# An FFT-correlation attention with a gated expert FFN: one 128-lag transform rewritten as pairs of half-height matmuls, and the first units reordered

**Trace summary.** The page is one execution under the profiler, slowest core; times in us unless marked ns, Lnnn a source line. Parts: engine busy times, 40 slices in busy tenths (PEclk is TensorE's granted clock), DMA queues, the critical chain, the costliest instruction groups (busy, mean ns, idle before and its releaser), DMA issues.

```text
span 1288.2 us, 24300 instructions
## 1 busy us (share of the span) xinstructions
PE 1222.2 (95%) x6464; PEld 1031.1 (80%) x6464; DVE 993.5 (77%) x3396; ACT 987.9 (77%) x1858; POOL 807.1 (63%) x774
## 2 busy tenths in 40 slices
PE   3449999999999999999999999999999999999997
PEld 2337788888888888888888888888888888888886
DVE  6788877888787788878778887877888787787732
ACT  6878788877878887787888788878878887887720
POOL 2656576676667667666766766676676667666620
PEclk9969999999999999999999999999999999999999
DMA  6321221201111111111111111111111111111010
GB/s 210 104 91 58 66 67 42 66 30 59 65 65 65 41 65 33 56 65 65 65 41 65 37 53 65 65 65 41 65 39 51 65 65 65 41 65 48 11 33 33
DMA packets 29438, 77.04 MB, mean 60 GB/s; under 512 B 4320, under 2 KB 4448, under 8 KB 29408
## 3 DMA queue, kind: packets, MB, share of 16 engines
q1 hardware_dynamic: 29408, 76.69, 17.7%
HBM read 59.90 MB, written 16.78 MB: 60 GB/s over the span
## 4 chain that ended last, share of the span: by engine, by line
PE 89%; DVE 4%; ACT 3%; DMA 1%; issue 1%; SPq 0%; POOL 0%; DVEq 0%; ACTq 0%; POOLq 0%
PE bank L352 27%; PE bank L354 26%; PE bank L353 26%; PE bank L362 4%; PE bank L411 4%; PE bank L430 2%; DVE bt_lo L771 1%; DVE aw_lo L771 1%; DMA res<-a_t 1%; DVE rest L711 0%; DMA res<-x 0%; ACT wo_s L496 0%; ACT qs L496 0%; ACT bank L594 0%; ACT bt_hi L496 0%
## 5 line engine op out<-in xcount | busy, mean ns | idle before, releaser
L352 PE MATMUL bank<-aw_hi,t_hi 128*128 128x288 f32 (+1 forms) x768 | 252.5, 329 | 1.1 <-DVE t_lo L802 1.1
L354 PE MATMUL bank<-aw_hi,t_lo 128*128 128x288 f32 (+1 forms) x768 | 252.7, 329 | 0.0
L353 PE MATMUL bank<-aw_lo,t_hi 128*128 128x288 f32 (+1 forms) x768 | 252.4, 329 | 0.0
L661 POOL TENSOR_TENSOR qs<-qs,ke_i 128x512 f32<-128x512 f32 x64 | 82.6, 1291 | 258.8 <-ACT ke_i L561 258.8
L352 PE MATMUL bank<-bt_hi,t_hi 128*128 128x512 f32 x512 | 202.6, 396 | 1.4 <-DVE t_lo L802 1.1
L353 PE MATMUL bank<-bt_lo,t_hi 128*128 128x512 f32 x512 | 202.5, 395 | 0.0
L354 PE MATMUL bank<-bt_hi,t_lo 128*128 128x512 f32 x512 | 202.4, 395 | 0.0
L352 PEld LDWEIGHTS bank<-aw_hi,t_hi 128*128 128x128 f32 x768 | 144.7, 188 | 14.1 <-issue 1.3
L353 PEld LDWEIGHTS bank<-aw_lo,t_hi 128*128 128x128 f32 x768 | 144.8, 188 | 12.9
L354 PEld LDWEIGHTS bank<-aw_hi,t_lo 128*128 128x128 f32 x768 | 144.8, 188 | 11.5
L496 ACT ACTIVATE ke_r<-bank 64x512 f32<-64x512 f32 x128 | 75.6, 590 | 57.5 <-PE bank L354 56.6
(11 more groups left out here) (113 smaller groups left out, 3481.7 us busy)
## 6 DMA issues: line engine op xcount, KB each, us to landing
xa<-x SPq DMA_DIRECT2D x32, 512.0 KB, 3.3
c<-ctx SPq DMA_DIRECT2D x64, 256.0 KB, 3.5
res<-x SPq DMA_DIRECT2D x32, 512.0 KB, 3.8
out<-y SPq DMA_DIRECT2D x32, 512.0 KB, 2.9
y<-b_t SPq DMA_DIRECT2D x10, 256.0 KB, 3.1
res<-a_t SPq DMA_DIRECT2D x6, 256.0 KB, 4.1
y<-a_t SPq DMA_DIRECT2D x5, 256.0 KB, 3.1
act_in<-a_t SPq DMA_DIRECT2D x5, 256.0 KB, 4.2
```

The costliest lines, as they stand in the source:

```text
L352: nc.tensor.matmul(dst, st[0], mv_[0], start=start, stop=False)
L353: nc.tensor.matmul(dst, st[0], mv_[1], start=False, stop=False)
L354: return nc.tensor.matmul(dst, st[1], mv_[0], start=False, stop=stop)
L661: tt(qs[:, :], qs[:, :], ke_i[:, s, :], ALU.mult).then_inc(q_terms, 1)
```

**Timings so far.**

| what | value |
|---|---|
| median of 3 runs | 1289.72 us (1288.62 to 1290.75) |
| profiled execution | 1290.0 us, span 1288.2 us |
| TensorE (PE) busy | 1222.2 us, 95% |
| VectorE (DVE) busy | 993.5 us, 77% |
| ScalarE (ACT) busy | 987.9 us, 77% |
| GpSimd (POOL) busy | 807.1 us, 63% |
| PE busy from 200 to 600 us | 400.00 of 400 us |
| PE busy from 0 to 100 us, by 20 us | 3.61, 12.30, 7.58, 10.90, 10.31 us |
| DVE busy from 0 to 100 us, by 20 us | 7.93, 15.90, 14.84, 18.73, 15.31 us |

**Computes.**

```
q = layernorm(x); k = v = ctx                # per channel, along the 128 positions:
corr = ifft(fft(q) * conj(fft(k))).real
w, idx = top_k(corr, 9); w = softmax(w)      # 9 delays for every channel
out = sum_i w_i * v[min(idx_i + pos, 127)]
x = x + out
t = layernorm(x); scores = t @ Wr.T          # then the 16 best of 64 experts
G = softmax of the top 16 scores, scattered
x = x + 2 * einsum(einsum(t, A) * G, B)
```

**Patch.** The sums and differences of lags t and t+64 are formed on VectorE (`sa`), the normalisation is applied to them, and the transposed `sa` has the sums in partitions 0 to 63 and the differences in 64 to 127. The transform of each half is a matmul that contracts over 64 partitions, into a bank of its own (`P_WA`, `P_WB`). KO goes into the bank of `P_WB`; it is copied with two half copies into the upper halves of `ke_r` and `ke_i`, where four half copies filled `ko_r` and `ko_i`. The spectra are read out with one copy each, where each had two half copies (that of `P_WB` turns the sign, except in partition 0, which is set to 1). In units 0 to 3 the lags go to another bank (`P_FIRST`), and KE and Q of the next unit wait for less. The first matmuls wait for the first of three groups of constants. In the first rows `stage_hi` and `stage_lo` of a part are issued later, on VectorE behind the selection.

```diff
+            def folded():
+                st = const("fold_fwd")
+                up, down = slice(0, HALF), slice(HALF, L)
+                for n, (a, b) in enumerate(((0, 0), (0, 1), (1, 0))):
+                    first, final = n == 0, n == 2
+                    on_a = nc.tensor.matmul(P_WA[:, :], st[a][up, :], wt_op[b][up, :], start=first, stop=final)
+                    on_b = nc.tensor.matmul(P_WB[:, :], st[a][down, :], wt_op[b][down, :], start=first, stop=final)
+                on_a.then_inc(wa_mm, 1)
+                on_b.then_inc(wb_mm, 1)
...
-            pe.wait_ge(split_ready, len(const_stage))
+            pe.wait_ge(split_ready, 1)
...
             def start_unit(u):
-                after(pe, marked8, u)
-                after(pe, w_exp, u)
+                if isinstance(u, int) and u <= FIRST_UNITS:
+                    after(pe, ke_r_out, u)
+                    after(pe, ke_i_out, u)
+                else:
+                    after(pe, marked8, u)
+                    after(pe, w_exp, u)
...
-                after(pe, top_step, 5 * u - 1)
+                if isinstance(u, int) and u <= FIRST_UNITS:
+                    after(pe, q_swapped, u)
+                    after(pe, zc, u)
+                else:
+                    after(pe, top_step, 5 * u - 1)
...
-                        three(P_WE[:, :], const("even_fwd"), pair(wt_op), True, True).then_inc(we_mm, 1)
-                        three(P_WO[:, :], const("odd_fwd"), pair(wt_op), True, True).then_inc(wo_mm, 1)
+                        folded()
...
-                        swapped(we_s, P_WE).then_inc(we_swapped, 1)
-                        swapped(wo_s, P_WO).then_inc(wo_swapped, 1)
+                        copy(wa[:, :], P_WA[:, :]).then_inc(wa_out, 1)
+                        nc.scalar.activation(wb[:, :], P_WB[:, :], ACT.Identity, bias=wb_bias, scale=wb_scale)\
+                            .then_inc(wb_out, 1)
...
-                        copy(ko_r[0:HALF, :], P_KO[0:HALF, :])
-                        copy(ko_r[HALF:L, :], P_KO[0:HALF, :])
-                        copy(ko_i[0:HALF, :], P_KO[HALF:L, :])
-                        nc.scalar.mul(ko_i[HALF:L, :], P_KO[HALF:L, :], -1.0).then_inc(ko_out, 1)
+                        copy(ke_r[HALF:L, s, :], P_KO[HALF:L, :])
+                        copy(ke_i[HALF:L, s, :], P_KO[0:HALF, :]).then_inc(ko_out, 1)
...
+                tt(sa[:, :, 0:HALF], w[:, :, 0:HALF], w[:, :, HALF:L], ALU.add)
+                tt(sa[:, :, HALF:L], w[:, :, 0:HALF], w[:, :, HALF:L], ALU.subtract)
                 nc.vector.reciprocal(w_inv[:, :], w_sum[:, :]).then_inc(top_step, 1)
-                tt(w[:, :, :], w[:, :, :], w_inv[:, :, None].broadcast_to([L, NT, L]), ALU.mult).then_inc(w_ready, 1)
+                tt(sa[:, :, :], sa[:, :, :], w_inv[:, :, None].broadcast_to([L, NT, L]), ALU.mult).then_inc(w_ready, 1)
```

More of the change, by code:

```diff
@@ L52 @@
 PLAIN = ("ident", "corr_inv")
-SPLIT = ("even_fwd", "even_fwd_v", "odd_fwd", "odd_fwd_v", "even_inv", "odd_inv")
+SPLIT = ("even_fwd", "even_fwd_v", "odd_fwd_v", "fold_fwd", "inv_1", "inv_2")
 def constant_matrices():
@@ L59, in constant_matrices, with spectrum, columns @@
     k = np.arange(1, HALF)
[L60 to L68, removed]
+    alt = 1.0 - 2.0 * (t % 2)
+    turn_e = 2 * np.pi * k / L
+    turn_o = np.pi * (2 * np.arange(HALF) + 1) / L
+    def spectrum(first, at, turn):
+        return np.concatenate([first, np.cos(np.outer(at, turn))], 1), -np.sin(np.outer(at, turn))
+    def columns(re_0, im_0, at):
+        re, im = spectrum(re_0[:, None], at, turn_e)
+        return np.concatenate([re, im_0[:, None], im], 1)
+    even_q = columns(np.zeros(L), alt, t)
+    even_v = columns(np.ones(L), alt, t)
+    even_v[L - 1, 0] += L
+    odd = np.concatenate([np.cos(np.outer(t, turn_o)), -np.sin(np.outer(t, turn_o))], 1)
     odd_v = odd.copy()
     odd_v[L - 1] -= odd.sum(0)
[L71 to L79, removed]
+    lag = np.concatenate([t[:HALF], t[:HALF - 1:-1]])
+    corr = columns(alt / 2, np.zeros(L), t).T * (2.0 / L)
+    h = t[:HALF] + 0.5
+    fold = np.zeros((L, L))
+    fold[:HALF, 1:HALF] = np.cos(np.outer(h, turn_e))
+    fold[:HALF, HALF:] = -np.sin(np.outer(h, turn_o))
+    fold[HALF:, 0] = alt[:HALF]
+    fold[HALF:, 1:HALF] = -np.sin(np.outer(h, turn_e))
+    fold[HALF:, HALF:] = np.cos(np.outer(h, turn_o))
+    at = t - 0.5
+    inv_1 = np.concatenate([alt[None] / 2, np.cos(np.outer(turn_e, at)), np.cos(np.outer(turn_o, at))]) / L
+    inv_2 = np.concatenate([np.full((1, L), 0.5), -np.sin(np.outer(turn_e, at)), np.sin(np.outer(turn_o, at))]) / L
+    return dict(ident=np.eye(L), corr_inv=corr[:, lag], even_fwd=even_q, even_fwd_v=even_v, odd_fwd_v=odd_v,
+                fold_fwd=fold, inv_1=inv_1, inv_2=inv_2)
 def high_part(a):
@@ L94, in constant_arrays @@
         parts += [hi, high_part(m[n] - hi)]
-    sign = np.where(np.arange(L) <= HALF, 1.0, -1.0).astype(np.float32)[:, None]
+    first = np.arange(L) == 0
+    sign = np.stack([np.where(np.arange(L) <= HALF, 1.0, -1.0), np.where(first, 0.0, -1.0), np.where(first, 1.0, 0.0)],
+                    1).astype(np.float32)
     return plain, np.concatenate(parts, 1).astype(np.float32), sign
@@ L117, in build @@
         split = sb("split", [L, 2 * len(SPLIT), L], fp32r)
-        sign = sb("sign", [L, 1])
+        signs = sb("signs", [L, 3])
+        sign, wb_scale, wb_bias = (signs[:, n:n + 1] for n in range(3))
         ident = plain[:, 0, :]
@@ L134, in build @@
         ke_i = sb("ke_i", [L, 2, CH])
-        ko_r = sb("ko_r", [L, CH])
-        ko_i = sb("ko_i", [L, CH])
         rest = sb("rest", [L, NT, L])
         w = sb("w", [L, NT, L])
+        sa = sb("sa", [L, NT, L])
         wt_op = [sb(f"wt_{p}", [L, CH], fp32r) for p in ("hi", "lo")]
[L140 to L145, removed]
+        z1_op = [sb(f"z1_{p}", [L, CH], fp32r) for p in ("hi", "lo")]
+        z2_op = [sb(f"z2_{p}", [L, CH], fp32r) for p in ("hi", "lo")]
+        z1 = sb("z1", [L, CH])
+        wa = sb("wa", [L, CH])
+        z2 = sb("z2", [L, CH])
+        wb = sb("wb", [L, CH])
         res = sb("res", [L, 2, D])
@@ L176, in build @@
         P_T = bank[3:5]
-        P_KO, P_WO = bank[3], bank[4]
-        P_WT = P_WE = bank[5]
+        P_KO = P_WB = bank[3]
+        P_WT = P_WA = bank[5]
         P_Q = bank[6]
@@ L181, in build @@
         P_KE = P_CORR = bank[7]
-        P_EXP = P_Q
+        P_FIRST = bank[1]
+        FIRST_UNITS = 4
         SCORES = GROUPS[2][1] - GROUPS[2][0] - EXPERTS
@@ L233, in build @@
         zeroed = sem("zeroed")
-        q_lo, c_lo, q_terms, e_terms, o_terms = (sem(n) for n in ("q_lo", "c_lo", "q_terms", "e_terms", "o_terms"))
-        ze, zo, ze_lo, zo_lo = (sem(n) for n in ("ze", "zo", "ze_lo", "zo_lo"))
+        q_lo, c_lo, q_terms, z1_terms, z2_terms = (sem(n) for n in ("q_lo", "c_lo", "q_terms", "z1_terms", "z2_terms"))
+        z1_sum, z2_sum, z1_lo, z2_lo = (sem(n) for n in ("z1_sum", "z2_sum", "z1_low", "z2_low"))
         ln1, ln2, rstd1, rstd2 = (sem(n) for n in ("ln1", "ln2", "rstd1", "rstd2"))
@@ L240, in build @@
             sem(n) for n in ("q_out", "q_hi", "c_hi", "wt_hi", "q_swapped", "ke_r_out", "ke_i_out", "ko_out"))
-        t_hi, we_swapped, wo_swapped, ze_hi, zo_hi, w_exp, ln_out, gate_exp = (
-            sem(n) for n in ("t_hi", "we_swapped", "wo_swapped", "ze_hi", "zo_hi", "w_exp", "ln_out", "gate_exp"))
+        t_hi, wa_out, wb_out, z1_hi, z2_hi, w_exp, ln_out, gate_exp = (
+            sem(n) for n in ("t_hi", "wa_out", "wb_out", "z1_high", "z2_high", "w_exp", "ln_out", "gate_exp"))
         split_ready = sem("split_ready")
@@ L252, in build, with first, corr_bank, exp_bank @@
         ln1_step, ln2_step, top_step, gate_step = (sem(n) for n in ("ln1_step", "ln2_step", "top_step", "gate_step"))
-        wt_mm, q_mm, ke_mm, t_mm, we_mm, wo_mm, corr_mm, ko_mm, out_mm, h_mm, y_mm = (
-            sem(n) for n in ("wt_mm", "q_mm", "ke_mm", "t_mm", "we_mm", "wo_mm", "corr_mm", "ko_mm", "out_mm",
+        wt_mm, q_mm, ke_mm, t_mm, wa_mm, wb_mm, corr_mm, ko_mm, out_mm, h_mm, y_mm = (
+            sem(n) for n in ("wt_mm", "q_mm", "ke_mm", "t_mm", "wa_mm", "wb_mm", "corr_mm", "ko_mm", "out_mm",
                              "h_mm", "y_mm"))
+        def first(u):
+            return isinstance(u, int) and u < FIRST_UNITS
+        def corr_bank(u):
+            return P_FIRST if first(u) else P_CORR
+        def exp_bank(u):
+            return P_FIRST if first(u) else P_Q
         def after(eng, s, n):
@@ L310, in _, with load_split @@
             load_c(0, 0)
-            for n, dst in enumerate(const_stage):
-                sp.dma_start(dst, split_c[:, n * CH:(n + 1) * CH]).then_inc(split_in[n], 16)
+            def load_split(n):
+                sp.dma_start(const_stage[n], split_c[:, n * CH:(n + 1) * CH]).then_inc(split_in[n], 16)
+            load_split(0)
+            sp.dma_start(signs[:, :], sign_c).then_inc(const_in, 16)
```

(144 more changed lines are left out.)

13 lines of the change are left out of this document (5 added, 8 removed).

**Predicted.** The prediction took TensorE to bound the kernel apart from the first rows. From 1290 us it took 34 us for the pairs and 11 us at the start, giving 1245 us, range 1227 to 1272.

**After the run.** The edit cost 1.2% of the run time.

The changed kernel takes 1303.67 us (median of 4 runs, 1301.89 to 1305.76) against 1289.17 us before, a ratio of 1.0116 (95% interval 1.0103 to 1.0128): slower, by about 14.5 us or 1.2%. That is clear of the spread of the runs, but under the 2% from which a change counts as slower here, so on that scale the kernel is the same. The profiled execution has a span of 1303.9 us.

The account below looks back on a forecast made before the run.

Parts of the forecast that it names:

- TensorE sets the time: Apart from the first rows, TensorE, busy all 400 us from 200 to 600 us, bounds the time if other engines keep up.
- The pairs run side by side: Transform of w: half-height matmuls on different rows and banks overlap, saving 0.55 us a unit net, about 34 us over 62.
- the price of the mode: Transform of w: entering and leaving half-height mode costs 0.08 us for each of two changes, 0.16 us.
- 0.72 us: Transform of w: saving a unit before mode changes, three slots of 0.24 us going if pairs overlap.
- The additions fit the slack: VectorE before w is ready: 1.37 us of slack, passed by about 0.5 us in odd units if stretched; less expected.
- The way to slower: Pairs not overlapping, both mode changes costing, additions delaying TensorE 0.5 us in 31 odd units: 1304 us; slower 0.07.
- At the start 11 us are gained: Start: waits of 17.2 us on exponentials and 10.4 us on constants shortened, only 11 us counted because VectorE is busy.

Follow-up runs that it names:

- the pairs alone: Kernel before with WE and WO taken in half-height pairs, no sums or differences formed, WO in the bank of KO: 1266.90 us, ratio 0.9829.

**Why the prediction was wrong.**

The kernel became 14.5 us slower (1289.17 to 1303.67 us), where 44 us of gain were forecast. The main cause is the two operations on VectorE that form sums and differences of the weights. They stand between the selection and the transposes for which TensorE waits: left out, they give back 28.9 us (1274.77 us). Most of that, 19.6 us, is lost because GpSimd's operations run beside them. The second cause is the staging of FFN weights, put behind the selections: at its old places the kernel takes 12.1 us less (1291.61 us). Both undone, it takes 1261.85 us.

The account, from the kernel before: the pairs alone -22.3 us; what else the change has (earlier KE and constants, fewer copies) -5.1 us, the difference of 1266.90 and 1261.85 us; the additions +28.9 us; the staging +12.1 us. That sums to +13.6 us; 14.5 were measured. The -5.1 us lie at the start: the fifth of the FFN transposes, of which there are two in each row, start at 167.02 us with both undone and at 173.63 us with the pairs alone, while the rows are alike (36.86 and 36.80 us).

- *TensorE sets the time, and what leaves its queue leaves the time.* True of the kernel before, and of the pairs alone, where TensorE stayed busy in all of 200 to 1000 us. In the changed kernel it no longer held: TensorE was busy 392.45 of 400 us. The condition "as long as the other engines keep up" did not hold, and it was the point to work out.
- *The pairs run side by side and save 0.55 us a unit, 34 us.* The mechanism was right, the size too large. Both matmuls of a pair start at the same time, and the transform fell from 1.46 to 0.90 us (odd units of the kernel with the pairs alone, mean). The mis-sized term is the price of the mode: I took two changes of 0.08 us, the price of passing from the fp32 transposes to the split matmuls. The matmul ahead of the pairs and the one behind them are each 0.10 us longer as well as the first and last pair. What is left of 0.72 us is 0.36 a unit (22.3 us over 62 units), so the changes cost 0.36 and not 0.16. The Trainium skill (TensorEngine Tiling (Array Packing), Key Properties) says that changing the mode drains the engine. The trace agrees that each change costs time, at these prices; that it is a drain, no row shows.
- *The additions fit the slack, "I expect less" than 0.5 us in odd units, and they stood in the sum as nothing.* This is the step that failed, and the one that turned the sign: a wait of TensorE was put at nothing, although the stretched scaling of the kernel before pointed to 0.5 us. In odd units of the changed kernel GpSimd's subtractions run beside them; the second addition took 1.51 us and the scaling 1.58 us, against 0.42 and 0.69 us in even units with GpSimd idle. From first addition to scaled weights it is 3.79 us in odd units; before, the scaling took 1.84 us, with 1.37 us of slack behind it. TensorE's last Q matmul was followed by the transposes 0.61 us too late on average in odd units. With GpSimd's subtractions cut to 8 of 512 columns, the additions kept, the chain was 1.82 us and the kernel 19.6 us faster (1284.04 us). The Trainium skill (SBUF — State Buffer, SBUF: two separate sides) says that a VectorE operation with two operands in SBUF and a GpSimd operation that reads SBUF exclude each other for a whole instruction. The trace agrees: the second addition ended 0.29 us after the GpSimd operation beside it, and where the scaling started 0.12 us ahead of GpSimd, without the additions, it took 0.72 us and GpSimd's operation 1.74.
- *The way to slower had the additions make TensorE wait 0.5 us in 31 odd units.* The wait at the transposes was near that, 0.61 us, but the price of the additions is larger: the rows without them took 36.85 us and with them 37.78, 0.93 us a row. Beside those 0.61 us, about 0.2 us a row go ahead of the transform, where TensorE waits for low parts that VectorE makes late, and about 0.1 us around the transposes elsewhere, in even units above all. VectorE itself waits 49.7 us for the residual's load from 200 to 1200 us. Those waits come with the additions: without them there are none, and with GpSimd's operations cut they are 1.3 us.
- *At the start 11 us are gained.* The waits on the exponentials and the constants did go. But the later staging had no term in the sum: VectorE made four low parts of weights ahead of the product for which TensorE waits (36.6 to 41.1 us), buffers came free later (a load waits for the low part made from the buffer's last content), and ScalarE stood 4.5 us at loads with the copy of the transposed weights behind them. The first FFN row started 8.3 us later than before (104.19 against 95.87 us). With the staging at its old places it started at 94.31 us, no earlier than with the pairs alone (94.31), and at 91.07 when the additions are gone too. Freed of both, the new order of the first units is 6.6 us ahead by the fifth transposes (167.02 against 173.63 us with the pairs alone), where 11 were counted. I counted two waits by their length; behind them others came up: with the old places TensorE waited 11.9 us for the folded weights and 9.3 us for that product from 0 to 160 us.
- *The way to slower, 1304 us.* That its time is nearly the measured one is chance, for it is made of other parts: it took the pairs as not overlapping, which they do, put the additions at 15 us where they cost 28.9, and left out the staging. It is no explanation of the result.

**What to carry to other kernels.**

When work leaves a saturated engine, redo the slack of every chain that feeds it, with the work that the change adds to that chain, at the durations that it has beside its worst neighbour and not at those of an operation alone. An addition on VectorE with both operands in SBUF, 0.42 us by itself, took 1.51 us here beside GpSimd: look in the trace at what GpSimd does in that very interval, and which of the two starts first. And staging work moved out of the way of one chain stood here in the queue ahead of another, and held the buffers that the next loads needed (first FFN row 8.3 us later).

**What the runs showed of the hardware.**

- Two half-height split matmuls on upper and lower partitions, into two banks, start within 0.03 us of each other and take the slot of one (0.23 us for the middle pair); entering and leaving this mode cost 0.36 us a round, spread over the first and last pair and the matmul on either side.
- An addition over 128x256 takes 0.42 us beside an idle GpSimd and up to 1.51 us beside a subtraction on GpSimd, and the GpSimd operation grows from 1.29 to 1.47 us. The scaling over 128x512 took 1.58 us where GpSimd's operation had started first, and 0.72 us where it started 0.12 us ahead of GpSimd's, which then took 1.74 us.
- Waits of a tenth or two of a us between matmuls show in the starts but not in the idle time: TensorE's starts after the last Q matmul were on average 0.61 us late in odd units (1.31 us in place of 0.70 from that group's first start to the transposes), and the view of waits has 12.0 us over 27 of them, 0.44 us each.
